# Two conv layers with group norm: x and the output stored as (image, row, channel, column) in place of (image, channel, row, column)

## The chip, the cores and the metric

The kernel runs on one core of one Trainium2 chip. The metric is device time in microseconds of one execution, lower is better. TensorE (PE) does the matmuls, ScalarE (ACT) and VectorE (DVE) the elementwise work and the statistics, GpSimd (POOL) one subtraction per tile and the issue of the stores, SyncE (SP) the issue of the loads. The core's 16 DMA engines move everything between HBM and the on-chip memory; a load or store is cut into packets, here of 4 KB (one row of 1024 float32 of one channel) each.

## The reference

x is 8 images of 8 channels of 1024 x 1024, float32 (268 MB). Two layers, each with its own weight (8 x 8 x 3 x 3) and bias:

```
def _gn(v, G=4, eps=1e-5):          # group norm, 2 channels a group, no affine
    g = v.reshape(B_, G, C_ // G, H_, W_)
    m, s = mean(g, (2, 3, 4)), var(g, (2, 3, 4))
    return ((g - m) / jnp.sqrt(s + eps)).reshape(v.shape)

x = x + conv3x3(_gn(x), L0_conv_weight, padding 1) + L0_conv_bias
x = x + conv3x3(_gn(x), L1_conv_weight, padding 1) + L1_conv_bias
```

The mean and the variance run over a whole image of a group, so a layer can't begin on an image before the layer's input is complete for that image.

## The kernel before, in words

A tile is 16 input rows by 8 channels, 128 partitions of 1024 columns (partition = row in the tile x 8 + channel), 512 KB. It gives 14 output rows (112 partitions, 448 KB). An image has 74 tiles (TILES), so 8 images and two layers make 1184 tasks, of which 16 are short "bottom" ones. The result y of layer 0 goes through a buffer in HBM, y (L76), which is laid out (image, row, channel, column): row by row, the channels inside a row. The last 22 tiles of an image's y stay on the chip in y_cache instead.

For each task:
- SP loads x_in (L401) from x for layer 0 or from y for layer 1, four tasks ahead (it waits for high_ready of task k - 4, L368). Tasks of layer 1 that are in y_cache load only a small overlap (L379).
- ACT makes x_hat (L462, the normalized tile), resid (L442, the tile plus bias) and high (L468, x_hat in fp16).
- POOL makes low = x_hat - high (L307), two tasks ahead, inside `store`, and then issues the store of the task (L736, to y or to out; L728 for the small overlap in the cache).
- PE runs three products (high by w_high, high by w_low, low by w_high), each of 3 taps by 2 halves of 512 columns: 18 matmuls (L513) into one of two PSUM buffers. A bottom task has 6.
- DVE adds conv and resid (L660) and, for layer 0, takes the statistics of y (L677). It also takes the statistics of the next image's x from 64 "chunks" of 16 rows (L579, L580), which SP loads separately (L333): each image of x is so read twice.

The order of tasks is fixed by `walk`. First `walk_gather`: the 64 chunks of image 0, with 8 buffers, and in the middle of it `scale_weights`, which waits for 28 small weight loads of ACT's queue (L415). Then `walk_first`: layer 0 of image 0, a chunk of image 1 with each of its first 64 tasks. Then `walk_middle` for b = 1 to 7: layer 1 of image b - 1 in turn with layer 0 of image b, and, for b up to 6, the chunks of image b + 1. Then `walk_last`: layer 1 of image 7.

x and out are laid out (image, channel, row, column), as the arrays of the reference are. A tile of x is thus 8 runs of 64 KB that lie 4 MB apart. `load_chunk` (L328), `rows` (L372) and `store` (L735) name such a tile as "c r w -> r c w": consecutive partitions are 4 MB apart in HBM. A tile of y is one run of 512 KB, "(r c) w".

Of the kernel before, what the change touches and what calls it, by code (L numbers as in the profile page):

```python
# [28 lines left out]
F32 = mybir.dt.float32  # L29
# [9 lines left out]
ROWS_IN = P // C  # L39
ROWS_OUT = ROWS_IN - 2  # L40
# [17 lines left out]

def conv_preact_program(nc, x, weight0, weight1, bias0, bias1, avg_x, avg_y, avg_y_last,
                        edge_keep, out):  # L60
    B, _, H, W = x.shape
    HALVES = W // BANK
    TILES = -(-H // ROWS_OUT)
    LAST_ROWS = H - (TILES - 1) * ROWS_OUT
# [11 lines left out]
    y = nc.dram_tensor("y", [B, H, C, W], F32, kind="Internal").ap()  # L76
# [16 lines left out]
    def walk_gather(eng, do_chunk, first, end):  # L93

        with eng.Fori(first, end) as i:
            for s in range(FIRST_RING):
                do_chunk(Chunk(0, FIRST_RING * i + s, s, i, FIRST_RING))
# [103 lines left out]
    def number(k):  # L201
        return 4 * k.q + k.slot
# [20 lines left out]
    with ExitStack() as ctx:  # L223
# [86 lines left out]
        def chunk_place(c):  # L310

            if c.ring == FIRST_RING:
                return y_cache[:, c.slot * W:(c.slot + 1) * W], first_loaded[c.slot]
            return chunks[:, c.slot, :], chunk_loaded[c.slot]
# [7 lines left out]
        @block.sync  # L322
        def _(sp):
            place_register = sp.alloc_register("place")
            wait_registers = [sp.alloc_register(f"wait_count{n}") for n in range(3)]

            def load_chunk(c):
                src = x[c.image, :, bass.ds(c.index * ROWS_IN, ROWS_IN), :].rearrange("c r w -> r c w")  # L328

                if not (isinstance(c.use, int) and c.use == 0):  # L330
                    sp.wait_ge(chunk_done, CHUNKS * c.image + c.index - c.ring + 1)
                buffer, signal = chunk_place(c)
                sp.dma_start(buffer, src).then_inc(signal, 16)  # L333


            for s in range(FIRST_RING):
                load_chunk(Chunk(0, s, s, 0, FIRST_RING))
            walk_gather(sp, load_chunk, 1, CHUNKS // FIRST_RING)

            def held(value, least, most):  # L340

                if isinstance(value, int):
                    return value
                sp.reg_mov(place_register, value)  # L344
                return sp.snap(place_register, min_val=least, max_val=most)

            def load_tile(k):
                if k.layer == 1 and k.cached:
                    offset = held((k.tile - SEAM) * W, W, (CACHED - 1) * W)
                elif k.edge is None:  # L350
                    first_row = held(k.tile * ROWS_OUT - 1, 0, H - ROWS_IN)
                if k.layer == 1 and k.edge == "bottom":

                    q0 = phase_q(k.image + 1)
                    final = isinstance(k.image, int) and k.image == B - 1
                    counts = (16 * (q0 + (0 if final else 1)), 16 * (q0 - (1 if final else 0)),
                              TILES * (k.image + 1))
                    for register, count in zip(wait_registers, counts):  # L360
                        sp.reg_mov(register, count)
                    for s in range(RING):
                        sp.wait_ge(stored[s], wait_registers[s // 2])

                    sp.wait_ge(y_moments_done, wait_registers[2])

                elif (done := after(k, RING)) is not None:
                    sp.wait_ge(high_ready, done)  # L368

                def rows(first, n):  # L370
                    if k.layer == 0:
                        return x[k.image, :, bass.ds(first, n), :].rearrange("c r w -> r c w")  # L372
                    return y[k.image, bass.ds(first, n), :, :].rearrange("r c w -> (r c) w")

                if k.layer == 1 and k.cached:

                    above = (rows(SEAM * ROWS_OUT - 1, 1) if k.seam
                             else y_cache[P - 2 * C:P - C, bass.ds(offset - W, W)])
                    sp.dma_start(y_cache[0:C, bass.ds(offset, W)], above  # L379
                                 ).then_inc(loaded[k.slot], 16)  # L380
                    if k.edge == "bottom":
                        for n in range(1, STACK):
                            sp.dma_start(y_cache[n * LAST_K:n * LAST_K + C, bass.ds(offset, W)], above
                                         ).then_inc(edge_loaded[1, "bottom"], 16)
                elif k.edge == "top":

                    sp.dma_start(x_in[0:C, k.slot, :], rows(1, 1)
                                 ).then_inc(edge_loaded[k.layer, "top"], 16)
                    sp.dma_start(x_in[C:P, k.slot, :], rows(0, ROWS_IN - 1)
                                 ).then_inc(loaded[k.slot], 16)  # L390
                elif k.edge == "bottom":

                    n = LAST_ROWS + 1
                    for p in range(0, STACK * LAST_K, LAST_K):
                        signal = edge_loaded[0, "bottom"] if p else loaded[k.slot]
                        sp.dma_start(x_in[p:p + n * C, k.slot, :], rows(H - n, n)
                                     ).then_inc(signal, 16)
                        sp.dma_start(x_in[p + n * C:p + LAST_K, k.slot, :], rows(H - 1, 1)
                                     ).then_inc(edge_loaded[0, "bottom"], 16)
                else:  # L400
                    sp.dma_start(x_in[:, k.slot, :], rows(first_row, ROWS_IN)  # L401
                                 ).then_inc(loaded[k.slot], 16)

                if k.chunk is not None:
                    load_chunk(k.chunk)

            walk(sp, load_tile)
# [288 lines left out]
        @block.gpsimd  # L696
        def _(pool):
            nc.gpsimd.memset(band[:, :, :, :], 0.0).then_inc(band_zeroed, 1)
            pool.wait_ge(max_found, 2)
            nc.gpsimd.partition_all_reduce(w_max_all[:, :], w_max[:, :], P,  # L700
                                           bass.bass_isa.ReduceOp.max).then_inc(max_shared, 1)

            tile_register = pool.alloc_register("tile")

            def store(k):
                if helped(k):

                    if (done := after(k, 2)) is not None:
                        pool.wait_ge(conv_done, done)
                    pool.wait_ge(low_ready, number(k) + 2)  # L710
                    split_low(nc.gpsimd, k.q + (k.slot + 2) // RING, (k.slot + 2) % RING,
                              k.then_last)
                stays = k.layer == 0 and k.cached


                tile = k.tile
                if not isinstance(tile, int) or (stays and not isinstance(k.q, int)):
                    pool.reg_mov(tile_register, tile)
                    tile = pool.snap(tile_register, min_val=SEAM + (not k.seam) if stays else 0,
                                     max_val=TILES - 1 if k.edge == "bottom" else TILES - 2)  # L720
                if stays:


                    pool.wait_ge(y_moments_done, TILES * k.image + k.tile)
                    pool.wait_ge(y_ready, number(k) + 1)
                    dst = (y[k.image, SEAM * ROWS_OUT, :, :] if k.seam
                           else in_cache(tile - 1, P - C, P))
                    pool.dma_start(dst, in_cache(tile, C, 2 * C)).then_inc(stored[k.slot], 16)  # L728
                    return
                pool.wait_ge(y_ready, number(k) + 1)  # L730
                n = LAST_ROWS if k.edge == "bottom" else ROWS_OUT
                if k.layer == 0:
                    dst = y[k.image, bass.ds(tile * ROWS_OUT, n), :, :].rearrange("r c w -> (r c) w")
                else:
                    dst = out[k.image, :, bass.ds(tile * ROWS_OUT, n), :].rearrange("c r w -> r c w")  # L735
                pool.dma_start(dst, y_out[C:C + n * C, k.slot, :]).then_inc(stored[k.slot], 16)  # L736


            pool.wait_ge(pads_zeroed, 2)
            split_low(nc.gpsimd, 0, 0)  # L740
            split_low(nc.gpsimd, 0, 1)
            walk(pool, store)

            for s in range(RING):
                pool.wait_ge(stored[s], 16 * (TASKS // RING))
# [44 lines left out]
```

## Time and profile before

| | |
|---|---|
| median of three runs | 4964.42 us (4960.62 to 4964.79) |
| time of the profiled execution | 4971.2 us |
| its span (first to last instruction) | 4969.5 us |
| PE busy | 4639.1 us, 93% |
| ACT, POOL, DVE busy | 76%, 62%, 61% |
| moved by the DMA engines | 1268 MB, 255 GB/s over the span |
| granted clock of TensorE, mean | 0.998 |

The page of the profile has the busy time of each engine over the whole span, and in 40 equal slices; behind it stand queries of the trace for a stretch of time. For the DMA engines two figures count: what they moved, and the share of their time in which they had a packet under way. Both are given for a stretch, and for each of the two queues that matter, q1 (the loads that SP issues) and q0 (the stores that GpSimd issues).

### The profile page before, as it was taken

How to read it: one execution, taken by the hardware profiler on the slowest of the kernel's cores; microseconds unless marked ns; L12 is line 12 of the kernel's file. 1: busy time of each engine (PE TensorE's matmuls, PEld its weight loads, DVE VectorE, ACT ScalarE, POOL GpSimd, SP SyncE). 2: the span in 40 equal slices, each digit the busy share in tenths (PEclk: the TensorE clock that was granted, in tenths of full speed). 3: DMA queues.
4: the chain of work that ended last, by engine and by line, in shares of the span. 5: the costliest groups of instructions: out<-in, count | busy, mean ns of one | idle time of the engine just before them, and what ended most of it. 6: DMA issues, size and time to landing. Idle time of an engine off the chain costs nothing.

```text
span 4969.5 us, 81099 instructions
## 1 busy us (share of the span) xinstructions
PE 4639.1 (93%) x21216; PEld 2041.3 (41%) x21216; DVE 3045.4 (61%) x3718; ACT 3769.6 (76%) x3581; POOL 3100.0 (62%) x2374
## 2 busy tenths in 40 slices
PE   0689999999999999999999999999999999999999
PEld 0233444444444444444444444444444444444444
DVE  6778666676666666666666666666666665444433
ACT  0567777788777877778777787778777788888886
POOL 0356666666666666666666666666666667666666
PEclk9999999999999999999999999999999999999999
DMA  9998799988999789997899978998799986786577
GB/s 232 269 321 246 213 269 302 273 229 245 285 303 268 224 250 291 305 257 219 259 296 295 253 220 266 300 286 242 230 275 298 274 231 197 236 253 203 145 237 214
DMA packets 369578, 1268.38 MB, mean 255 GB/s; under 512 B 59752, under 2 KB 60136, under 8 KB 369512
## 3 DMA queue, kind: packets, MB, share of 16 engines
q1 hardware_dynamic: 221944, 802.27, 58.9%
q0 software_dynamic: 144128, 465.17, 27.9%
q10 hardware_dynamic: 3440, 0.27, 0.1%
q14 instruction: 48, 0.39, 0.0%
q8 instruction: 18, 0.29, 0.0%
HBM read 796.39 MB, written 459.54 MB: 253 GB/s over the span
## 4 chain that ended last, share of the span: by engine, by line
PE 63%; DMA 16%; issue 8%; DVE 7%; ACT 2%; SPq 2%; POOL 1%; DVEq 1%; POOLq 0%; ACTq 0%
PE conv L513 63%; DMA x_in<-y 8%; DMA x_in<-x 5%; DMA y_cache<-x 3%; DVE y_out L660 2%; ACT high L468 2%; SPq L333 1%; DVE x_moments L580 1%; DVE x_moments L579 1%; DVE y_cache L660 1%; DVE y_moments L677 1%; ACT resid L442 0%; POOL low L307 0%; DVE tmp L632 0%; SPq L344 0%
## 5 line engine op out<-in xcount | busy, mean ns | idle before, releaser
L307 POOL TENSOR_TENSOR low<-x_hat,high 128x1024 f16<-128x1024 f32 x1168 | 2420.9, 2073 | 1380.5 <-ACT high L468 1342.9
L660 DVE SCALAR_TENSOR_TENSOR y_out<-conv,w_unscale,resid 128x1024 f32<-128x1024 f32 x1008 | 1293.5, 1283 | 1392.8 <-PE conv L513 1380.5
L513 PE MATMUL conv<-high,w_high 128*128 128x512 f16 x7008 | 1715.3, 380 | 149.7 <-ACT high L468 135.2
L462 ACT ACTIVATE x_hat<-x_in,affine 128x1024 f32<-128x1024 f32 x1008 | 1249.5, 1240 | 765.5 <-DMA x_in<-y 470.5
L513 PE MATMUL conv<-low,w_high 128*128 128x512 f16 x7008 | 1708.7, 379 | 6.3 <-POOL low L307 6.1
L513 PE MATMUL conv<-high,w_low 128*128 128x512 f16 x7008 | 1712.2, 379 | 0.0
L468 ACT CAST high<-x_hat 128x1024 f16<-128x1024 f32 x1184 | 1222.1, 1032 | 0.5
L442 ACT ACTIVATE resid<-x_in,bias 128x1024 f32<-128x1024 f32 x1008 | 1142.4, 1133 | 68.0 <-DMA x_in<-x 62.7
L513 PEld LDWEIGHTS conv<-high,w_high 128*128 128x128 f16 x7008 | 661.7, 97 | 1041.1 <-issue 172.5
L513 PEld LDWEIGHTS conv<-low,w_high 128*128 128x128 f16 x7008 | 678.8, 97 | 849.7 <-POOL low L307 10.3
L513 PEld LDWEIGHTS conv<-high,w_low 128*128 128x128 f16 x7008 | 680.7, 97 | 843.8 <-issue 6.1
L677 DVE BATCH_NORM_STATS2 y_moments<-y_out 128x512 f32 (+1 forms) x832 | 535.2, 685 | 67.1 <-DVE y_out L660 65.0
L736 POOL DMA_DIRECT2D out<-y_out x592 | 368.1, 622 | 230.4 <-DVE y_out L660 218.1
L660 DVE SCALAR_TENSOR_TENSOR y_cache<-conv,w_unscale,resid 128x1024 f32 (+1 forms) x176 | 225.8, 1283 | 363.1 <-PE conv L513 362.3
L462 ACT ACTIVATE x_hat<-y_cache,affine 128x1024 f32 (+1 forms) x176 | 218.3, 1240 | 201.0 <-DMA y_cache<-y_cache 110.6
L579 DVE BATCH_NORM_STATS2 x_moments<-chunks 128x512 f32 (+1 forms) x448 | 303.2, 677 | 0.0
L580 DVE BATCH_NORM_STATS2 x_moments<-chunks 128x512 f32 (+1 forms) x448 | 302.9, 676 | 0.0
L736 POOL DMA_DIRECT2D y<-y_out x416 | 230.4, 554 | 84.1 <-DVE y_out L660 76.4
L677 DVE BATCH_NORM_STATS2 y_moments<-y_cache (+1 forms) x336 | 216.1, 685 | 21.9 <-DVE y_cache L660 20.2
L442 ACT ACTIVATE resid<-y_cache,bias 128x1024 f32 (+1 forms) x176 | 199.6, 1134 | 36.7 <-DMA y_cache<-y_cache 36.7
L478 PE MATMUL stat<-mv,avg_x_sb 128*128 128x1 f32 x16 | 2.5, 224 | 153.3 <-DVE mv L600 153.3
L728 POOL DMA_DIRECT2D y_cache<-y_cache x168 | 89.3, 532 | 56.3 <-DVE y_cache L660 51.3
(57 smaller groups left out, 371.2 us busy)
## 6 DMA issues: line engine op xcount, KB each, us to landing
x_in<-x SPq DMA_DIRECT2D x576, 512.0 KB
out<-y_out POOLq DMA_DIRECT2D x584, 448.0 KB, 5.2
chunks<-x SPq DMA_DIRECT2D x448, 512.0 KB, 6.5
x_in<-y SPq DMA_DIRECT2D x408, 512.0 KB
y<-y_out POOLq DMA_DIRECT2D x416, 448.0 KB, 6.2
y_cache<-x SPq DMA_DIRECT2D x64, 512.0 KB, 16.1
y_cache<-y_cache SPq DMA_DIRECT2D x184, 32.0 KB
y_cache<-y_cache POOLq DMA_DIRECT2D x168, 32.0 KB, 5.0
```

What stands on the lines that cost most here:

```text
L307: eng.tensor_tensor(low[:, slot, 1:W + 1], x_hat[:, slot % 2, :], high[:, slot, 1:W + 1], ALU.subtract).then_inc(low_ready, 1)
L333: sp.dma_start(buffer, src).then_inc(signal, 16)
L442: nc.scalar.activation(resid[:, k.slot, :], src, ACT.Identity, scale=1.0, bias=bias[:, l:l + 1])
L462: nc.scalar.activation(x_hat[:, k.slot % 2, :], src, ACT.Identity, scale=affine[l][:, a:a + 1], bias=affine[l][:, a + 1:a + 2]).then_inc(x ...
L468: act.copy(high[:, k.slot, 1:W + 1], x_hat[:, k.slot % 2, :]).then_inc(high_ready, 1)
L513: last = pe.matmul(conv[:, ps, half, :], w[0:kk, l, kw, :], v[0:kk, k.slot, half * BANK + kw:half * BANK + kw + BANK], start=(part == 0 an ...
L579: nc.vector.bn_stats(x_moments[:, bass.ds(c.index * 12, 6)], buffer[:, 0:BANK])
L580: nc.vector.bn_stats(x_moments[:, bass.ds(c.index * 12 + 6, 6)], buffer[:, BANK:2 * BANK]).then_inc(chunk_done, 1)
L660: nc.vector.scalar_tensor_tensor(dst, conv[:, k.slot % 2, :, :].rearrange("p h n -> p (h n)"), w_unscale[:, l:l + 1], resid[:, k.slot, :], ...
L677: last = nc.vector.bn_stats(y_moments[:, bass.ds((k.tile * HALVES + half) * 6, 6)], src)
L728: pool.dma_start(dst, in_cache(tile, C, 2 * C)).then_inc(stored[k.slot], 16)
L736: pool.dma_start(dst, y_out[C:C + n * C, k.slot, :]).then_inc(stored[k.slot], 16)
```

## The change

x comes in as (image, row, channel, column), the output leaves in the same form, and the loads and stores of x and out take the form that those of y have. The arrays are transposed on the host, outside the measured time. Tile sizes, buffers, semaphores, the order of the work and all instructions of PE, ACT, DVE and POOL but for the addresses stay as they are; low is still made by GpSimd.

```
-    B, _, H, W = x.shape
+    B, H, _, W = x.shape
...
             def load_chunk(c):
-                src = x[c.image, :, bass.ds(c.index * ROWS_IN, ROWS_IN), :].rearrange("c r w -> r c w")
+                src = x[c.image, bass.ds(c.index * ROWS_IN, ROWS_IN), :, :].rearrange("r c w -> (r c) w")
...
                 def rows(first, n):
-                    if k.layer == 0:
-                        return x[k.image, :, bass.ds(first, n), :].rearrange("c r w -> r c w")
-                    return y[k.image, bass.ds(first, n), :, :].rearrange("r c w -> (r c) w")
+                    source = x if k.layer == 0 else y
+                    return source[k.image, bass.ds(first, n), :, :].rearrange("r c w -> (r c) w")
...
-                if k.layer == 0:
-                    dst = y[k.image, bass.ds(tile * ROWS_OUT, n), :, :].rearrange("r c w -> (r c) w")
-                else:
-                    dst = out[k.image, :, bass.ds(tile * ROWS_OUT, n), :].rearrange("c r w -> r c w")
+                store_to = y if k.layer == 0 else out
+                dst = store_to[k.image, bass.ds(tile * ROWS_OUT, n), :, :].rearrange("r c w -> (r c) w")
...
-    x = np.ascontiguousarray(inputs["x"])
-    arrays = {"x": x}
+    x = np.asarray(inputs["x"])
+    H, W = x.shape[2:]
+    arrays = {"x": np.ascontiguousarray(np.transpose(x, (0, 2, 1, 3)))}
...
-    return r.results[0]["out"]
+    return np.ascontiguousarray(np.transpose(r.results[0]["out"], (0, 2, 1, 3)))
```

## Rows read from the trace of the kernel before

**Rows 1.** The page: its span line, busy slices, clock, DMA.
```profile
span 4969.5 us, 81099 instructions
...
PE   0689999999999999999999999999999999999999
...
PEclk9999999999999999999999999999999999999999
DMA  9998799988999789997899978998799986786577
```

**Rows 2.** Windows: start:end, length, busy us (instructions) by engine, PEclk, DMA share, GB/s.
```profile
4740.00:4940.00 200.00, 200.00 (x924) 89.36 (x922) 66.09 (x52) 164.78 (x155) 137.46 (x103) 1.00 0.81 251
...
160.70:448.00 287.30, 252.48 (x1106) 103.27 (x1107) 226.90 (x302) 196.31 (x184) 157.83 (x121) 1.00 1.00 302
448.00:560.00 112.00, 104.32 (x470) 46.06 (x469) 84.77 (x122) 88.20 (x86) 71.08 (x56) 0.97 0.63 173
680.00:1060.00 380.00, 361.72 (x1646) 157.89 (x1645) 228.90 (x274) 289.53 (x275) 237.04 (x183) 1.00 0.95 281
1060.00:1140.00 80.00, 77.64 (x364) 35.06 (x363) 60.17 (x84) 67.73 (x67) 56.06 (x44) 1.00 0.74 210
...
4110.00:4640.00 530.00, 529.98 (x2444) 236.93 (x2445) 263.00 (x274) 441.02 (x413) 365.82 (x275) 1.00 0.73 220
```

**Rows 3.** The timeline of VectorE at the end: starts of the last evacuations.
```profile
4939.38 1.28 DVE L660 SCALAR_TENSOR_TENSOR y_out<-conv,w_unscale,resid 128x1024 f32<-128x1024 f32 x1 [2.62 <-PE conv L513]
...
4955.00 1.28 DVE L660 SCALAR_TENSOR_TENSOR y_out<-conv,w_unscale,resid 128x1024 f32<-128x1024 f32 x1 [2.62 <-PE conv L513]
4958.90 1.28 DVE L660 SCALAR_TENSOR_TENSOR y_out<-conv,w_unscale,resid 128x1024 f32<-128x1024 f32 x1 [2.62 <-PE conv L513]
```

**Rows 4.** Waits from 200 to 400: engine, line, releaser, us, times, longest.
```profile
ACT x_hat L462 <- DMA x_in<-x: 64.4, 43, 1.8
```

**Rows 5.** Waits from 680 to 1060.
```profile
ACT x_hat L462 <- DMA x_in<-y: 82.3, 42, 5.1
```

**Rows 6.** DMA queues from 100 to 130: packets, MB, share of 16 engines.
```profile
q1 hardware_dynamic: 1968, 7.19, 104.0%
```

**Rows 7.** DMA queues from 200 to 400.
```profile
q1 hardware_dynamic: 12192, 44.41, 76.4%
q0 software_dynamic: 5446, 19.55, 26.4%
```

**Rows 8.** DMA queues from 4740 to 4940.
```profile
q1 hardware_dynamic: 7276, 26.43, 45.4%
q0 software_dynamic: 7430, 23.68, 35.6%
```

**Rows 9.** DMA issues from 560 to 680: size, median us to landing.
```profile
y<-y_out POOLq DMA_DIRECT2D x15, 448.0 KB, 3.7
out<-y_out POOLq DMA_DIRECT2D x15, 448.0 KB, 5.6
```

**Rows 10.** The timeline of the first 160 us, on VectorE and PE.
```profile
6.24 0.69 DVE L579 BATCH_NORM_STATS2 x_moments<-y_cache 128x512 f32 x1 [0.95 <-DMA y_cache<-x]
...
78.16 0.54 DVE L551 TENSOR_SCALAR band_abs<-band 128x768 int32<-128x768 int32 x1
...
83.21 0.69 DVE L579 BATCH_NORM_STATS2 x_moments<-y_cache 128x512 f32 x1
...
84.40 0.68 DVE L579 BATCH_NORM_STATS2 x_moments<-y_cache 128x512 f32 x1
...
148.12 0.69 DVE L579 BATCH_NORM_STATS2 x_moments<-y_cache 128x512 f32 x1 [1.01 <-DMA y_cache<-x]
...
160.71 2.72 PE L513 MATMUL conv<-high,w_high 128*128 128x512 f16 x6 [5.68 <-ACT high L468]
```

**Rows 11.** DMA queues from 15 to 66.
```profile
q10 hardware_dynamic: 2542, 0.14, 6.7%
```

**Rows 12.** Line L401: duration of the issues, ns min/median/max.
```profile
L401 SPq DMA_DIRECT2D x_in<-x x576: 536/560/1594, 134.8 to 4618.6; - x192
L401 SPq DMA_DIRECT2D x_in<-y x408: 327/345/1182, 682.1 to 4928.4; - x136
```

**Rows 13.** Line L736: the same for the stores.
```profile
L736 POOL DMA_DIRECT2D out<-y_out x592: 555/620/655, 528.9 to 4960.5; - x198
L736 POOL DMA_DIRECT2D y<-y_out x416: 551/551/865, 169.1 to 4483.1; - x139
```

More of the change, by code:

```diff
@@ L779 @@
         arrays[f"bias{l}"] = np.ascontiguousarray(np.asarray(inputs[f"L{l}_conv_bias"]).reshape(C, 1))
-    for name, a in constants(x.shape[2], x.shape[3]).items():
+    for name, a in constants(H, W).items():
         arrays[name] = np.ascontiguousarray(a.astype(np.float32))
@@ L785 @@
            for n, a in arrays.items()}
-    out = nc.dram_tensor("out", x.shape, F32, kind="ExternalOutput").ap()
+    out = nc.dram_tensor("out", arrays["x"].shape, F32, kind="ExternalOutput").ap()
     conv_preact_program(nc, out=out, **aps)
     r = run_bass_kernel_spmd(nc, [arrays], core_ids=[0])
-    return r.results[0]["out"]
+    return np.ascontiguousarray(np.transpose(r.results[0]["out"], (0, 2, 1, 3)))
```

## The prediction

> **What bounds the kernel now.** I read the page first, then the windows by stage, the waits of a stage, and the DMA queues of a stage. The page shows PE near full and the DMA engines near full at the same time [rows 1], so the question is which of the two ends last in each stage. The windows answer it. From 4740 to 4940 (layer 1 of the last image) PE is busy without a gap [rows 2]; the last six evacuations span 4939.38 to 4958.90 [rows 3], so a task of 18 matmuls costs PE 3.904 us (call it 3.905), and the trace records 924/200 = 4.62 matmuls a us at full speed. 1168 full tasks by 3.905 and 16 bottom ones by a third of that, 1.30, are 4582 us of PE work, which the change doesn't touch. PE starts at 160.7 [rows 10], and its last matmul ends with the last evacuation's start, 4958.9 [rows 3]; 10.6 us of tail follow up to the end of the span. So PE stands still for 4958.9 - 160.7 - 4582 = 216 us of its own stretch, and for 160.7 us ahead of it. These 377 us are all that can be won.
>
> Where the 216 us lie comes from the counts of matmuls divided by 4.62, against the length of the window [rows 2]. `walk_first`, 160.7 to 448: 1106/4.62 = 239.4 of 287.3, 48 us lost. 448 to 560: 10 us. 680 to 1060, the part of a `walk_middle` in which layer 1 comes from HBM: 24 us. 1060 to 1140, the turn to the next image: 1 us. 4110 to 4640, the last `walk_middle`, which loads no chunks: about 1 us. Six images have the stretch like 680 to 1060: 216 - 48 - 10 - 7 (the last 860 us) leaves 151, or 25 for each of the six with its turn. The lost stretches are those with the DMA share at 0.95 to 1.0; those at 0.73 to 0.81 lose nothing. And the waits there name the loads: in 200 to 400 ACT's x_hat waits 64 us for x_in<-x [rows 4], in 680 to 1060 82 us for x_in<-y [rows 5].
>
> **What a packet costs.** Share of a queue by 16 engines by the window, over its 4 KB packets (MB / 0.004096). x alone, 100 to 130: 1.04 x 16 x 30 / 1755 = 0.284 us [rows 6]. In `walk_first`: x loads 0.764 x 3200 / 10842 = 0.225, y stores 0.264 x 3200 / 4773 = 0.177 [rows 7]. In the last layer: y loads 0.454 x 3200 / 6453 = 0.225, out stores 0.356 x 3200 / 5781 = 0.197 [rows 8]. The y form is the one that x and out get. The y stores are the cheapest, and a store of 448 KB lands in 3.7 us into y but in 5.6 us into out, in the same stretch [rows 9]. The y loads are the unclear row: 0.225, like the x loads in `walk_first`, though in a stretch in which nothing is short and a packet may include waiting. I take 0.177 for x and out after the change, the nearest row of the new form at full load, and keep 0.225 as the other end.
>
> [...]
>
> **Step 1, the first image's statistics.** Now the 64 chunks come 2.25 us apart ((148.12 - 6.24)/63 [rows 10]), which is the 8 packets per engine x 0.284. After: 8 x 0.177 = 1.42, so the last chunk starts at 6.24 + 63 x 1.42 = 95.7. VectorE can do a chunk in 1.19 (83.21 to 84.40 [rows 10]) and `scale_weights` costs it 5.05 (78.16 to 83.21), so its own limit is 6.24 + 75 + 5.05 = 86.3; the eight buffers cover the 5.05 when the loads are the slower side. From the last chunk to PE's first matmul it is 12.6 us (160.71 - 148.12), untouched. PE starts at 108.3, 52.4 earlier; between 98.9 (VectorE's limit) and, at 0.225 a packet, 1.80 a chunk, 132. What could be late next are the weights: ACT's queue has 2542 small packets done by 66 [rows 11], about 50 a us or one for each x packet on each engine. If this is because the two take turns, they get faster with the x packets, 50 x 0.284/0.177 = 80 a us, and are done at 15 + 32 = 47 us, when VectorE reaches the middle, 6.24 + 32 x 1.42 = 52. If they don't, VectorE waits until 66: 14 us, of which the full buffers give back about 8 x (1.42 - 1.19) = 2. I take no wait.
>
> **Step 2, `walk_first`.** A task has 256 packets of x and 112 of y: 368 x 0.177/16 = 4.07 us against PE's 3.905, so the DMA engines still end last, but barely: 0.165 x 64 tasks = 10.6 us lost, down from 48. At both loads 0.225 it is 4.84 and nothing is won. The other engines have room, if little on VectorE, which has an evacuation of 1.28 and two pairs of statistics of 1.19 each [rows 3, 10], 3.7 us a task. The 10 us of 448 to 560 are mostly the turn of the statistics; I keep 8.
>
> **Step 3, the six middle images.** Where all five transfers run, two tasks (7.81 us of PE) have 384 packets in and 224 out: 608 x 0.177/16 = 6.73 us, a share of 0.86, near the 0.81 to 0.82 at which PE loses nothing now [rows 2]. So their 151 us shrink to the turns, which I put at 2 each: 12. That is 139 won. This is the largest term. The last 860 us keep their 7.
>
> **Step 4, the issues.** SP's load of x costs 560 ns, one of y 345 [rows 12]; POOL's store to out 620, one to y 551 [rows 13]. The queues lose 0.07 to 0.2 us an instruction: worth nothing in a stage bound by PE, since POOL waits on ACT and SP on buffers; what hides them stays. The tail of 10.6 keeps its length.
>
> **The sum.** Span 108.3 + 4582 + 10.6 + 8 + 12 + 7 + 10.6 = 4738.5 us. The profiled execution took 1.7 more than its span (4971.2 to 4969.5) and lay 6.8 above the median of the runs, so the median after is 4738.5 + 1.7 - 6.8 = 4733 us, 4.7% below 4964.4.
>
> **Rivals.** All as medians.
> (a) Contiguous loads cost 0.225, as the y loads do now. For it: that row, the only one of loads of this form. Against: it is from a stretch with idle engines. Then PE starts at 132, `walk_first` keeps 48, and the middle, 384 x 0.225 + 224 x 0.177 = 126/16 = 7.9 us per two tasks, stays just bound by DMA: I keep 60 of 151. 132 + 4582 + 48 + 8 + 60 + 7 + 10.6 = 4848, median 4843.
> (b) Another ceiling stands behind the layout, at the most that the trace has seen, 320 GB/s in 200 to 400. Then a chunk takes 1.64 us, PE starts at 122, `walk_first` (1.51 MB a task, 4.7 us) keeps its 48, and the middle, 2.49 MB in 7.78 us, is free: 122 + 4582 + 48 + 8 + 12 + 7 + 10.6 = 4790, median 4785. [...]
> (c) The packets are long because the queue is full, not because of the pitch: then x packets stay as they are, and so does the time, 4964. Against it are the y stores, 0.177 in the very stretch with the fullest engines.
> (d) Slower: x, y and out get the same form, and images of the same 32 MB, so tiles of the same number in three arrays collide in HBM. Prologue gains stay (52 us, only one stream), but in the middle, where two tasks have 496 to 608 packets, now about 0.222 each (0.95 x 16 x 0.004096/281 GB/s), it decides from 0.227 on: 6 x 48 pairs of tasks with a mean of 557 packets are 10,000 us for each us of a packet, and 52/10,000 = 0.005. At 0.25 (between the 0.225 and the 0.284 that loads show) it is 0.028 x 10,000 = 280, with 70 in `walk_first`, 4964 - 52 + 280 + 70 = 5262. Against it: y in and out at neighbouring tiles run side by side now without it.
>
> **How the numbers follow.** Forecast 0.67, (a) 0.12, (b) 0.12, (c) 0.05, (d) 0.04. The best case is VectorE's limit in the prologue and no DMA loss at all, 98.9 + 4582 + 8 + 4 + 10.6 = 4703, median 4698. The range from 4695 to 4840 takes in the forecast with its bounds, (b), and about half of (a). 0.2% (10 us) is about what a measurement of this kernel can tell from no change: faster 0.91, same 0.05, slower 0.04.
>
> **What would show each step.** In the profile after: chunks 1.2 to 1.5 us apart and PE's first matmul near 108 (step 1; 132 is (a)); no long wait of VectorE ahead of L551; in 150 to 350 tasks 3.9 to 4.1 us apart and the wait for x_in<-x gone (step 2; 4.65 is (a) or (b)); in the middle PE without gaps and the DMA share near 0.86 where it is 0.95 (step 3); the q1 packets at 0.18 against 0.23 to 0.28; SP's L401 for x at 345 ns (step 4). The prediction is wrong if the DMA share stays near 1 in the middle while GB/s doesn't rise, or if the six stretches still lose 20 us each, with a releaser other than a load.

## The result and the profile after

The median went from 4964.42 to 4761.17 us (4759.85 to 4761.73, three runs), a ratio of 0.9586 with a 95% interval of 0.9566 to 0.9606. The forecast was 4733, the range 4695 to 4840. The profiled execution took 4759.85 us, its span 4758.1.

The page of the changed kernel: span, busy slices of PE and the DMA engines, and the chain that ended last. It answers to [rows 1]; lines of the code moved up by one to three.

```profile
span 4758.1 us, 81099 instructions
...
PE   1999999999999999999999999999999999999999
...
PEclk9999999999999999999999999999999999999999
DMA  9995898778988789877898778987789876776476
...
PE 82%; DMA 5%; DVE 5%; issue 4%; ACT 1%; SPq 1%; POOL 1%; DVEq 0%; ACTq 0%; POOLq 0%
```

PE is full from the second slice on, and 5% of the chain is DMA, most of it loads. The windows by stage, with the columns of [rows 2]: `walk_first`, its turn, the stretch with layer 1 from HBM, the turn behind it.

```profile
108.00:395.00 287.00, 281.68 (x1294) 124.34 (x1293) 265.19 (x359) 230.94 (x220) 185.93 (x144) 1.00 0.90 326
395.00:500.00 105.00, 98.72 (x444) 43.84 (x443) 70.55 (x93) 78.88 (x76) 64.15 (x51) 0.97 0.64 196
...
620.00:1000.00 380.00, 378.08 (x1745) 168.34 (x1743) 254.04 (x316) 308.11 (x294) 251.71 (x196) 1.00 0.84 282
1000.00:1080.00 80.00, 78.48 (x362) 34.74 (x360) 49.32 (x57) 64.99 (x63) 52.43 (x41) 1.00 0.76 242
```

Where [rows 2] had 1106 matmuls in the 287 us of `walk_first` and 1646 in 380 us of the middle, there are now 1294 and 1745 (full speed is 4.62 a us, 1326 and 1756). The DMA share in the middle fell from 0.95 to 0.84 at 282 GB/s against 281: the same bytes in less time of the engines. The queues say whose packets shrank. First 60 to 90 (x alone), then 150 to 350 (`walk_first`), then 4540 to 4740 (last layer), against [rows 6 to 8]:

```profile
q1 hardware_dynamic: 3211, 11.70, 100.9%
```
```profile
q1 hardware_dynamic: 14624, 53.23, 73.1%
q0 software_dynamic: 5855, 20.40, 25.3%
```
```profile
q1 hardware_dynamic: 6884, 25.03, 41.8%
q0 software_dynamic: 6734, 24.18, 35.8%
```

By the working of the prediction (share x 16 x window over the 4 KB packets), x alone went from 0.284 to 1.009 x 16 x 30 / 2856 = 0.170 us a packet, x in `walk_first` from 0.225 to 0.180. In the last layer the y loads are at 0.219 (0.225 before), which the change didn't touch, but the stores to out are at 0.194 (0.197 before), and these it did touch. The stores of y in `walk_first`, which it didn't touch, went from 0.177 to 0.163.

The first image's statistics, timeline of VectorE and PE, against [rows 10]:

```profile
49.53 0.69 DVE L578 BATCH_NORM_STATS2 x_moments<-y_cache 128x512 f32 x1 [0.18 <-DMA y_cache<-x]
...
50.74 0.54 DVE L550 TENSOR_SCALAR band_abs<-band 128x768 int32<-128x768 int32 x1
...
55.78 0.69 DVE L578 BATCH_NORM_STATS2 x_moments<-y_cache 128x512 f32 x1
...
56.98 0.68 DVE L578 BATCH_NORM_STATS2 x_moments<-y_cache 128x512 f32 x1
...
92.61 0.69 DVE L578 BATCH_NORM_STATS2 x_moments<-y_cache 128x512 f32 x1
...
105.21 2.29 PE L512 MATMUL conv<-high,w_high 128*128 128x512 f16 x5 [5.68 <-ACT high L467]
```

VectorE doesn't wait for the weights (band_abs starts 0.5 us after the last statistics). Up to there it often waits a little for a load, and a chunk comes every 1.4 us; behind it the buffers are full, and it runs at its own 1.19 us to the end. PE starts at 105.2.

### The profile page after: what moved, and what is told of

It is laid out like the page before. It is cut to its first block, busy times and chain, and to the rows that moved or that the text cites. A ratio compares the mean times of both kernels' runs of the same rounds, so it can differ in the third digit from the quotient of the medians.

```text
span 4758.1 us, 81099 instructions
## 1 busy us (share of the span) xinstructions
PE 4607.6 (97%) x21216; PEld 2053.0 (43%) x21216; DVE 3038.1 (64%) x3718; ACT 3771.8 (79%) x3581; POOL 3069.3 (65%) x2374
## 4 chain that ended last, share of the span: by engine, by line
PE 82%; DMA 5%; DVE 5%; issue 4%; ACT 1%; SPq 1%; POOL 1%; DVEq 0%; ACTq 0%; POOLq 0%
PE conv L512 82%; DMA x_in<-y 3%; DMA x_in<-x 1%; DVE y_out L659 1%; DVE x_moments L579 1%; DVE x_moments L578 1%; DMA y_cache<-x 1%; ACT high L467 1%; DVE y_moments L676 1%; DVE y_cache L659 1%; POOL low L307 0%; ACT x_hat L461 0%; DMA out<-y_out 0%; DVE guess L636 0%; SPq L333 0%
## 5 line engine op out<-in xcount | busy, mean ns | idle before, releaser
L512 PEld LDWEIGHTS conv<-high,w_high 128*128 128x128 f16 x7008 | 673.6, 97 | 875.8 <-issue 56.1
L733 POOL DMA_DIRECT2D out<-y_out x592 | 332.4, 562 | 229.5 <-DVE y_out L659 213.7
```

Source lines behind the costliest of these rows:

```text
L512: last = pe.matmul(conv[:, ps, half, :], w[0:kk, l, kw, :], v[0:kk, k.slot, half * BANK + kw:half * BANK + kw + BANK], start=(part == 0 an ...
```

## The experiments

The changed kernel alone doesn't say why the loads got faster, nor whether the stores count. The kernels of parts 1 to 3 were timed in rounds against the kernel before and have an interval; those of parts 4 and 5 ran once, and only their traces are read.

**1. Loads or stores.** x_only is the changed kernel with this:

```
-                store_to = y if k.layer == 0 else out
-                dst = store_to[...].rearrange("r c w -> (r c) w")
+                    dst = out[k.image, :, bass.ds(tile * ROWS_OUT, n), :].rearrange("c r w -> r c w")
```

> The changed kernel with out stored channel by channel, as before; only the loads of x are row by row. Theory (the gain is that of the x loads, and out's layout does nothing, since an out packet costs 0.194 us in the last layer after the change and 0.197 before): 4761 us, within 10 us. Rival (the stores share in the gain, 448 KB landing in 3.7 us into y and 5.6 into out before): about a third of the 203 us is missing, 4800 to 4850.

Measured: 4760.28 us, ratio 0.9597 (0.9561 to 0.9633). The whole gain. out_only is the kernel before with only that line in the new form:

> The kernel before with only the stores of out row by row. Theory (x loads are all): 4964 us, within 10. Rival (stores share in it): 4900 to 4940, all of it after 500 us, with the landing of the stores to out going from 5.6 towards the 3.7 of those to y.

Measured: 4931.45 us, ratio 0.9932 (0.9912 to 0.9953). So 0.7% by itself, which "within 10" doesn't allow, and nothing on top of the loads. The issues from 560 to 680 of out_only, against [rows 9]:

```profile
y<-y_out POOLq DMA_DIRECT2D x16, 448.0 KB, 3.7
out<-y_out POOLq DMA_DIRECT2D x15, 448.0 KB, 5.1
```

The stores to out land 0.5 us earlier in the new form, not the 1.9 us that lay between them and those to y. I read this so: while the x loads fill the DMA engines, a small relief of the stores is worth 35 us; once they don't, PE hides it. No run tests this reading.

**2. The distance of 4 MB.** The 8 channels of a tile lie 4 MB apart in the kernel before, and the long packets may come from that pitch (Theory A). pad_4k and pad_256 are the kernel before with

```
+    PAD = 1024          # pad_256: 64
+    padded = np.zeros((B, C, H * W + PAD), x.dtype)
+    padded[:, :, :H * W] = x.reshape(B, C, H * W)
...
+    aps["x"] = aps["x"][:, :, 0:H * W].rearrange("b c (h w) -> b c h w", w=W)
```

> The kernel before, channel by channel, but the channels of x lie 4 MB + 4 KB apart instead of 4 MB. Theory A (what costs is the distance of exactly 4 MB between the packets that run side by side): all or nearly all of the gain, 4760 to 4790, chunks 1.3 to 1.4 us apart in the prologue. Theory B (what costs is that a tile isn't one run): nothing, 4964, chunks 2.25 us apart.

> As pad_4k, but only 256 bytes added to the 4 MB. Theory A, if HBM spreads addresses finely: the gain, 4760 to 4800. Theory A, if it spreads them in steps of some KB: eight channels lie within 1.8 KB of each other modulo 4 MB, so they still collide, 4930 to 4964. Theory B: 4964.

Measured: 4947.0 us, 0.9975 (0.9953 to 0.9996), and 4952.0 us, 0.9974 (0.9955 to 0.9993). A quarter of a per cent each, where 4.1% were to be explained. The queue in pad_4k from 100 to 130:

```profile
q1 hardware_dynamic: 2016, 7.34, 103.6%
```

That is 1.036 x 16 x 30 / 1792 = 0.278 us a packet, against 0.284 before and 0.170 after; pad_256 has 1.037 x 480 / 1765 = 0.282. The pitch costs next to nothing in this access, and Theory A fell.

**3. The place in HBM, or the form of the load.** What also changes is the form in which the DMA is written: 16 rows x 8 channels x 1024 before, 128 x 1024 after. Theory C, new after part 2, is that this form decides and the place in HBM doesn't matter; by it row_pad has none of the gain of the x loads. Theory B is still that a tile must lie together. row_pad keeps the new place and takes the old form back (a gap of 256 bytes behind each row of an image makes it impossible to join rows and channels); chunks_scatter keeps the old place and takes the new form, for the chunks alone; chunks_new has both new, for the chunks alone.

```
row_pad:
+    padded[:, :, :C * W] = arrays["x"].reshape(B, H, C * W)      # C * W + 64 from row to row
-                src = x[c.image, bass.ds(c.index * ROWS_IN, ROWS_IN), :, :].rearrange("r c w -> (r c) w")
+                src = x[c.image, bass.ds(c.index * ROWS_IN, ROWS_IN), :, :]
chunks_scatter (of the kernel before):
-                src = x[c.image, :, bass.ds(c.index * ROWS_IN, ROWS_IN), :].rearrange("c r w -> r c w")
+                src = x[c.image, :, :, :].rearrange("c (g i) w -> (c g) i w", i=CHUNKS)[:, bass.ds(c.index, 1), :]...
chunks_new (of the kernel before, x_rows a second input):
+                src = x_rows[c.image, bass.ds(c.index * ROWS_IN, ROWS_IN), :, :].rearrange("r c w -> (r c) w")
```

> The changed kernel with 256 bytes between the rows of an image of x (32 KB + 256 B from row to row), so a tile of x is nearly one run in HBM, but the load has to be written as 16 rows x 8 channels x 1024 again and not as 128 x 1024. [...] Theory B (a tile must lie together in HBM): the gain stays, 4755 to 4775, chunks 1.2 to 1.4 us apart.

> The kernel before, x channel by channel; only the chunk loads change: a chunk is 128 rows of 4 KB that lie 256 KB apart over the whole image, in the form 128 x 1024 (the statistics then mix the groups, so the output isn't the reference's; the work is the same). Theory C: chunks 1.2 to 1.4 us apart in the prologue although nothing is together in HBM, about 55 us gained there and more in the middle: 4800 to 4870. Theory B: worse than before, chunks 2.25 us or more apart, 4965 or more.

> The kernel before with a second copy of x, row by row, from which only the chunks are loaded; x_in is loaded as before. Theory C and B alike: the same as a chunk load in the form 128 x 1024 gives, 4800 to 4870; the prologue gain of 55 us is all there, and the DMA engines in the middle are relieved by half of the x packets. Theory C says that chunks_scatter is within 10 us of this one; B says 100 us or more apart.

Measured: row_pad 4900.85 us, 0.9873 (0.9839 to 0.9908); chunks_scatter 4851.11, 0.978 (0.9747 to 0.9814); chunks_new 4845.53, 0.977 (0.9736 to 0.9803). The queue from 60 to 90 of row_pad, then of chunks_scatter, then of chunks_new:

```profile
q1 hardware_dynamic: 1912, 6.97, 99.8%
```
```profile
q1 hardware_dynamic: 3288, 11.95, 102.3%
```
```profile
q1 hardware_dynamic: 3281, 11.93, 101.8%
```

These are 0.998 x 480 / 1702 = 0.281, 1.023 x 480 / 2917 = 0.168 and 0.168 us a packet. ACT's small loads still run in that stretch of row_pad; from 100 to 130, with nothing beside them, its packets are at 0.278. Rows that lie 256 KB apart load at 0.168 in the form 128 x 1024, as fast as one run, and a tile that is nearly one run loads at 0.278 in the form 16 x 8 x 1024, against 0.284 in the kernel before. Theory B fell too. This is the main finding: not the layout but the form that it allows. chunks_scatter and chunks_new are 6 us apart, as Theory C has it, and PE starts at 104.4 and 104.8 in them. Not all of the gain is gone in row_pad, though: it came out 56 us below the kernel before and 24 below 4925, the least that I gave it with that gain all gone. out_only's 35 are its stores (out is in the new form there too); for the other 20 or so the place in HBM is left, and the two paddings gave nearly as much (12 to 20 us). Its first image and `walk_first` are those of the kernel before, with a first matmul at 160.03:

```profile
160.03 2.72 PE L513 MATMUL conv<-high,w_high 128*128 128x512 f16 x6 [5.68 <-ACT high L468]
```

SP's issue follows the form as well, 559 ns for x_in and 540 for the chunks in row_pad, 341 for the chunks in chunks_scatter:

```profile
L401 SPq DMA_DIRECT2D x_in<-x x576: 536/559/1013, 134.2 to 4556.7; - x192
```
```profile
L333 SPq DMA_DIRECT2D chunks<-x x448: 332/341/811, 85.2 to 3907.3; - x150
```

**4. Why the form counts.** No run here shows it, and no trace shows which engine writes which partition. What runs can do is rule explanations out. halves and quarters cut a chunk into 2 or 4 DMAs. I took it that 8 and 4 of the 16 engines would then work at a time, with 16 and 32 of the chunk's 128 packets each (32 x 0.28 is the 9 us in the expectation of quarters); the shares of 0.499 and 0.245 below are of that size. C2 and D are two explanations of the 0.28 us of the undivided load.

```
-                sp.dma_start(buffer, src).then_inc(signal, 16)
+                for part in range(PARTS):                 # 2 or 4
+                    n = ROWS_IN // PARTS
+                    src = x[c.image, :, bass.ds(c.index * ROWS_IN + part * n, n), :].rearrange("c r w -> r c w")
+                    sp.dma_start(buffer[part * n * C:(part + 1) * n * C, :], src).then_inc(signal, 16)
```

> The kernel before, but each chunk is loaded by two DMAs of 8 rows (form 8 x 8 x 1024, 64 partitions each). [...] Theory C2 (SP's side makes the descriptors of the form rows x channels at 2.25 us a chunk, and the packets only wait for that): the packets go down to 0.16 to 0.18, 2.6 us a chunk. Theory D (the 16 engines together reach a limit on the memory side): also 0.16 to 0.2 us a packet.

> [...] If the form itself made a packet long whatever runs beside it (0.28): 9 us a chunk.

The queue in halves from 20 to 60, in halves from 120 to 150, and in quarters from 20 to 60:

```profile
q1 hardware_dynamic: 1329, 4.85, 49.9%
```
```profile
q1 hardware_dynamic: 1702, 6.19, 51.2%
```
```profile
q1 hardware_dynamic: 1097, 4.00, 24.5%
```

The shares of 0.50 and 0.25 are as much as the whole time of 8 and of 4 engines. In halves a packet takes 0.499 x 640 / 1184 = 0.270 us at first, a chunk every 4.1 to 4.6 us:

```profile
47.07 0.69 DVE L582 BATCH_NORM_STATS2 x_moments<-y_cache 128x512 f32 x1 [2.83 <-DMA y_cache<-x]
...
51.71 0.69 DVE L582 BATCH_NORM_STATS2 x_moments<-y_cache 128x512 f32 x1 [3.35 <-DMA y_cache<-x]
...
55.83 0.70 DVE L582 BATCH_NORM_STATS2 x_moments<-y_cache 128x512 f32 x1 [2.83 <-DMA y_cache<-x]
...
103.05 0.69 DVE L582 BATCH_NORM_STATS2 x_moments<-y_cache 128x512 f32 x1 [1.31 <-DMA y_cache<-x]
...
105.64 0.69 DVE L582 BATCH_NORM_STATS2 x_moments<-y_cache 128x512 f32 x1 [1.31 <-DMA y_cache<-x]
```

That is half the rate of the kernel before, 1184/40 = 30 packets a us against 1755/30 = 58, at nearly the same length of a packet (0.270 against 0.284). So neither a limit of 2.25 us a chunk on SP's side (C2) nor one of all 16 engines together (D) can be what makes it long there. But the packets of halves don't stay long: 0.240 us from 60 to 70, 0.197 in the next ten us, 0.178 from 80 to 90, and 0.512 x 480 / 1511 = 0.163 from 120 to 150, 2.6 us a chunk. So a load in the form rows x channels can have short packets as well. SP's instructions are the same all the time, but one thing beside them changes, ACT's small loads (q10) end. Halves from 60 to 70, and from 80 to 90:

```profile
q1 hardware_dynamic: 371, 1.36, 49.8%
q10 hardware_dynamic: 371, 0.00, 3.7%
```
```profile
q1 hardware_dynamic: 522, 1.90, 51.5%
```

The small loads can't be what makes packets long by themselves: the kernel before has 0.284 with none beside them (100 to 130), the changed one 0.169 with them (15 to 50). In quarters, which has them too, packets are 0.245 x 640 / 977 = 0.161 in the first stretch, a chunk every 5.1 to 5.7 us there and not every 9. But whether their end sets halves free, no run here shows; and why the undivided load stays at 0.284 without small loads is open. The last run keeps the form rows x channels, with DMAs of half the size of those in halves and twice as many:

```
+                    first_c, n = 4 * (part % 2), 8        # 4 DMAs of 8 rows x 4 channels
+                    src = x[c.image, first_c:first_c + 4, bass.ds(c.index * ROWS_IN + part // 2 * n, n), :].rearrange("c r w -> r c w")
+                    sp.dma_start(buffer[part * 32:(part + 1) * 32, :], src).then_inc(signal, 16)
```

> The kernel before, each chunk loaded by four DMAs of 8 rows x 4 channels (32 partitions; the statistics mix the groups, so the output isn't the reference's). [...] In halves the packets took 0.27 us up to 70 us and fell to 0.16 only by 110. [...] If the long packets of halves came from the form, from the number of DMAs or from ACT's small loads beside them: 0.25 us or more up to 60 us here too.

The queue from 20 to 60:

```profile
q1 hardware_dynamic: 1765, 5.78, 42.2%
```

0.422 x 640 / 1411 = 0.191 us a packet (0.196 from 120 to 150): far below the 0.270 of halves in the same stretch and the 0.25 of the expectation, and above the 0.163 that halves comes to. A chunk comes every 3.6 us (40 us for the packets of 11 chunks), not every 2.6. The queue keeps the engines less busy than in halves (a share of 0.42 against 0.50), since SP issues one DMA every 0.93 us, 3.7 us for the four of a chunk:

```profile
19.25 41.06 SPq L336 DMA_DIRECT2D y_cache<-x  x44
```

What a packet reads when the queue is short is what ring_1 measures, the changed kernel with FIRST_RING = 1:

> The changed kernel with one buffer in place of eight for the 64 chunks of the first image, so one load is under way at a time and nothing else. If the time of a packet includes waiting when the queue is short (why y loads showed 0.225 us a packet and not 0.16), the packets here are above 0.2 us although no other transfer runs. If not, 0.16 to 0.17 as at full load, and the 0.225 came from the stores beside them.

```profile
q1 hardware_dynamic: 864, 3.15, 32.3%
```

With one load under way and nothing else (60 to 90), a packet reads 0.323 x 480 / 769 = 0.202 us against 0.170 with eight, as foreseen: with a short queue the reading is longer though nothing competes, and I read the difference as waiting. The 0.19 of eights is of that size. So in eights neither the form, nor the number of DMAs, nor ACT's small loads gave the long packets that halves has in its first 60 us; what did there stays open, since the queue of eights is also less full. Shown is that the form makes the packets of an undivided load long (part 3, 0.278 against 0.168), and that neither C2 nor D does. How it does so is not shown.

**5. Why stores to out cost more than those to y.** inner_out is the changed kernel with `store_to = y if k.layer == 0 else out if k.edge == "top" else z`, z being a buffer like y.

> The changed kernel, but layer 1 stores all tiles except the top one of each image to another buffer of the same kind as y instead of to out (so out is mostly not written). Is it where out lies that makes its stores land later and its packets cost 0.194 us in the last layer? If so, they land as early as those to y and cost 0.16 to 0.17. If it is what runs beside them (the loads that start with them), nothing changes: 0.19 us a packet, 4761 us.

The queue from 4540 to 4740, and the issues from 500 to 620:

```profile
q0 software_dynamic: 6653, 23.85, 34.5%
```
```profile
z<-y_out POOLq DMA_DIRECT2D x15, 448.0 KB, 5.9
y<-y_out POOLq DMA_DIRECT2D x15, 448.0 KB, 3.7
```

0.345 x 3200 / 5823 = 0.190 us a packet, and 5.9 us to landing against 3.7. Neither the place nor the form is the reason, since z has both as y has them. What is left is what runs beside these stores; no run varies that. The changed kernel's own trace agrees: in the stretch with layer 1 from HBM, 640 to 840, the order is turned round, and the stores to out land before those to y.

```profile
out<-y_out POOLq DMA_DIRECT2D x25, 448.0 KB, 4.9
y<-y_out POOLq DMA_DIRECT2D x22, 448.0 KB, 6.6
```

So the gap of [rows 9] belongs to its stretch, and was hardly a matter of layout at all (0.5 of the 1.9 us by out_only).

## Why the prediction was right, point by point

**What bounds the kernel** held: the DMA engines ended last in the stretches with a share of 0.95 to 1.0, and the time came out of these and of the first image's statistics. The 377 us of PE's idle time (216 and 160.7) became 61 (4747.9 - 105.2 - 4582) and 105.2.

**The cost of a packet** was forecast as 0.177 for x and out. For x it measured 0.170 alone and 0.180 in `walk_first`; out stayed at 0.194 in the last layer, where PE loses nothing. The value for x was right. But the landings of [rows 9] said nothing about the form (inner_out), and the pitch, which rival (c) sets against a full queue, isn't what acts (pad_4k, 0.278 against 0.284). What carried the number was that y already had the form that x got; that it was the form of the load and not the place in HBM, the prediction didn't know. Rival (a), 0.225 from the y loads, took a reading from a stretch with idle engines for a cost (in ring_1 a short queue reads 0.202 where the full one of the changed kernel reads 0.170); the stage after still reads 0.219 and PE loses nothing there. Rival (c) and rival (d) fell with the result, rival (b) with 381 GB/s from 5 to 90 us:

```profile
5.00:90.00 85.00, 0.00 (x0) 0.00 (x0) 79.15 (x135) 4.59 (x13) 0.37 (x1) 1.00 1.00 381
```

**Step 1**: forecast for PE's start 108.3, measured 105.2. Loads end last up to the weights and VectorE behind them, so the stage lies between the two prices that stood in the text (1.42 and 1.19 a chunk). The small loads of ACT's queue did get faster with the x packets: 2679 of them from 15 to 50, 77 a us, where I had 80.

```profile
q10 hardware_dynamic: 2679, 0.18, 5.7%
```

**Step 2**: 1294/4.62 = 280 of 287, 7 us lost (forecast 10.6), and 9 in the turn (forecast 8). One sign didn't come: ACT's wait for x_in<-x was to be gone and is still 37 us in 150 to 350 (64 in 200 to 400 before), but little of it reaches PE.

**Step 3** is the term that was mis-sized. The stretches were to lose nothing and each turn 2 us. In the first image of the middle, from 620 to 1090, the gaps between groups of matmuls add up to 5.7 us: 2.6 are eight late loads of up to 0.9 us, 3.1 the turn. Over all, 61 minus 7, 9 and the 3.4 of the last 320 us leaves 41, so 6 to 7 for each image (a remainder, not measured image by image). PE in one of the late loads, and in the turn:

```profile
715.23 1.47 PE L512 MATMUL conv<-high,w_high 128*128 128x512 f16 x6 [0.71 <-ACT high L467]
...
972.27 1.46 PE L512 MATMUL conv<-high,w_high 128*128 128x512 f16 x6 [0.59 <-DVE y_out L659]
...
980.08 0.28 PE L480 MATMUL stat<-mv,avg_y_sb 128*128 128x1 f32 x2
...
1013.89 1.47 PE L512 MATMUL conv<-low,w_high 128*128 128x512 f16 x6 [1.45 <-POOL low L307]
```

The small matmuls of the statistics count as matmuls in the windows, so the count by window hides the turn: I had read 1 us of loss there and given it 2. And ACT still waits 32 us for y loads in 640 to 840. The two queues take 0.609 and 0.296 of the engines' time there, 0.905 together, where the forecast for this stretch was 0.86. The stores are at the forecast price, 0.296 x 3200 / 5454 = 0.174 us a packet, the loads are not, 0.609 x 3200 / 9670 = 0.202 in place of 0.177 (some of which can be waiting). I read the late tiles as the cost of that share:

```profile
ACT x_hat L461 <- DMA x_in<-y: 31.9, 22, 3.4
```
```profile
q1 hardware_dynamic: 10871, 39.61, 60.9%
q0 software_dynamic: 6332, 22.34, 29.6%
```

**Step 4** held, and the issues did what it said (x loads 333 ns, stores to out 555), at no gain that can be told.

**The sum**: the span came out 19.6 us above the forecast, 23 from PE's gaps less 3 from its start. The other 8 us are the step from the profiled execution to the median. I carried over that the profiled one was 6.8 above; after, it is 1.3 below. One pair of executions is no basis for that.

## What to carry to other kernels

Where the DMA engines are full, look at the time of a packet in a stretch in which one kind of transfer is alone, and compare it with another load of the same bytes written in another form; here that was 0.28 against 0.17 us, and the change was worth 4.1%. These 512 KB loads were faster with the 128 partitions as their outermost dimension than with 16 rows of 8 (0.168 against 0.278), and the place in HBM hardly mattered (rows 256 KB apart were as good as one run): where a load fills 128 partitions, try that form first. And a packet read 0.202 us with one load under way and 0.170 with eight (ring_1 and the changed kernel): take prices from a full stretch.

## What the runs showed that I had not expected

- A padding of 4 KB or of 256 bytes to the distance of 4 MB gained about 0.25% (0.9953 to 0.9996, and 0.9955 to 0.9993), not 4%.
- 128 rows of 4 KB, each 256 KB from the next, load at 0.168 us a packet, as fast as 512 KB in one run.
- The same load in two halves, at a share of 0.50 of the engines, has two speeds, 0.27 and 0.16 us a packet, and passes from one to the other between 60 and 110 us without any change in SP's instructions, while ACT's small loads beside it come to their end.
- The gains don't add: stores alone 0.7%, loads alone 4.0%, both 4.1%; the chunk loads alone 2.3%.
